# Causal mask of self attention by 32 by 32 array tiles, with new durations and priorities in the kernel's planner

**Profiler page.** How to read it: one execution, slowest core, us unless ns; L and a number is a source line. 1 busy time by engine, 2 the same in 40 slices (tenths; PEclk the granted TensorE clock), 3 DMA queues, 4 the chain that set the end, 5 groups by cost and what they waited for, 6 DMA issues and landing times.

```text
span 417.1 us, 11331 instructions
## 1 busy us (share of the span) xinstructions
PE 391.3 (94%) x3867; PEld 295.7 (71%) x3867; DVE 302.5 (73%) x985; ACT 288.5 (69%) x782; POOL 134.8 (32%) x193
## 2 busy tenths in 40 slices
PE   7898999999899999999997798999999999999994
PEld 5776787877667677767675455665668788888883
DVE  3976987777897878774672887887466876987661
ACT  4134848878689698987994676776874766667651
POOL 5403242032245353450012581434032334334220
PEclk9999999999999999996998999999999999999997
DMA  7977953442445411131002044346423222212101
GB/s 209 161 200 257 325 177 81 123 135 109 155 129 164 114 60 40 42 73 54 2 9 77 22 152 161 130 175 186 159 91 132 65 77 54 84 44 68 47 24 33
DMA packets 23207, 45.88 MB, mean 110 GB/s; under 512 B 2792, under 2 KB 14792, under 8 KB 23152
## 3 DMA queue, kind: packets, MB, share of 16 engines
q1 hardware_dynamic: 20704, 36.59, 29.0%
q0 software_dynamic: 2048, 7.34, 6.3%
q10 hardware_dynamic: 400, 1.22, 0.9%
HBM read 26.80 MB, written 18.35 MB: 108 GB/s over the span
## 4 chain that ended last, share of the span: by engine, by line
PE 65%; DVE 9%; DMA 8%; ACT 8%; issue 4%; SPq 3%; another core or an unknown queue 1%; POOL 1%; DVEq 0%; ACTq 0%; POOLq 0%
PE ps L830 48%; PE ps L833 17%; DMA wqm<-in_wrouter 5%; DMA kv<-kd_d,idk 2%; ACT sc L1586 2%; DVE sc L1254 2%; ACT pT L1594 1%; SPq L753 1%; DVE nms L1261 1%; ACT okb L1692 1%; DMA kd_d<-kd 1%; DVE y L1287 1%; DVE kd L1437 0%; DVE scs L1239 0%
## 5 line engine op out<-in xcount | busy, mean ns | idle before, releaser
L1254 DVE CUSTOM_DVE_ANT_0 sc<-ps,mkb 112x375 f32<-112x375 f32 x128 | 64.9, 543 | 22.1 <-PE ps L830 22.0
L1586 ACT ACTIVATE sc<-sc,nm 112x375 f32<-112x375 f32 x128 | 76.1, 612 | 3.9 <-DVE nm L1254 3.7
L830 PE MATMUL ps<-wm,xsT 128*128 x168 | 59.9, 492 | 2.5 <-DVE eti L1366 1.5
L833 PE MATMUL ps<-cst,sc 112*125 112x112 f32 x384 | 57.3, 286 | 3.6 <-ACT oT L1605 3.5
L833 PEld LDWEIGHTS ps<-cst,sc 112*125 112x125 f32 x384 | 49.4, 194 | 14.7 <-issue 4.4
L1594 ACT ACTIVATE pT<-ps 125x448 f32<-125x448 f32 x96 | 50.5, 551 | 3.6 <-PE ps L833 3.2
L830 PEld LDWEIGHTS ps<-wm,xsT 128*128 128x128 f32 x168 | 30.1, 190 | 21.9 <-issue 20.5
L1580 ACT ACTIVATE pT<-ps 112x448 f32<-112x448 f32 x32 | 16.8, 544 | 22.6 <-PE ps L833 22.2
L830 PE MATMUL ps<-cxT,cqT 32*112 32x375 f32 x256 | 29.2, 528 | 1.7 <-DVE nm L1254 1.2
L1261 DVE TENSOR_REDUCE nms<-ps 112x2 f32<-112x224 f32 x64 | 22.3, 382 | 10.1 <-PE ps L830 10.0
L1692 ACT ACTIVATE okb<-okb,sm 112x64 f32<-112x64 f32 x64 | 21.4, 336 | 9.1 <-DVE sm L1489 8.8
(11 more groups left out here) (234 smaller groups left out, 941.4 us busy)
## 6 DMA issues: line engine op xcount, KB each, us to landing
kd_d<-kd SPq DMA_DIRECT2D x21, 384.0 KB, 2.6
xs_d<-xs SPq DMA_DIRECT2D x8, 896.0 KB, 5.9
wm<-in_wmoe SPq DMA_DIRECT2D x8, 768.0 KB, 4.5
cxp<-in_ctx SPq DMA_DIRECT2D x8, 420.4 KB
cxT<-in_ctxT SPq DMA_DIRECT2D x32, 93.8 KB, 3.5
xs<-xs_d SPq DMA_DIRECT2D x21, 128.0 KB, 2.0
mki<-in_mask SPq DMA_DIRECT2D x8, 164.1 KB, 3.5
out<-xbo SPq DMA_DIRECT2D x8, 112.0 KB, 1.9
```

What stands on the lines that cost most here:

```text
L830: return e.matmul(o, l, r, start=start, stop=stop)
L833: return e.transpose(o, i, ident[0:n, 0:n])
L1254: e.tensor_tensor_reduce(sc[:, m % RS, j, :], ps[0:S, bk, 0:NK], mkb[:, b % 2, :], 1.0, 3e38, ALU.add, ALU.min, nm[:, m % RS, j:j + 1]).th ...
L1586: e.activation(sc[:, n % RS, j, :], sc[:, n % RS, j, :], ACT.Exp, bias=nm[:, n % RS, j:j + 1], scale=-1.0).then_inc(a_ex, 1)
```

**Old kernel.**

- median of 3 runs: 415.4 us (414.6 to 419.2)
- profiled execution: its time / its span: 418.94 us / 417.1 us
- mean granted TensorE clock: 0.982
- PE busy: 391.3 us (94%)
- PEld (weight loads) busy: 295.7 us (71%)
- DVE busy: 302.5 us (73%)
- ACT busy: 288.5 us (69%)
- POOL busy: 134.8 us (32%)
- chain that ended last: PE 65%, DVE 9%, DMA 8%, ACT 8%

**Computes.**

```python
q = (x @ Wq + bq).reshape(B, S, H, Dh).transpose(0, 2, 1, 3)
k = (x @ Wk + bk).reshape(B, S, H, Dh).transpose(0, 2, 1, 3)
v = (x @ Wv + bv).reshape(B, S, H, Dh).transpose(0, 2, 1, 3)
scores = jnp.einsum('bhqd,bhkd->bhqk', q, k) / jnp.sqrt(jnp.float32(Dh))
causal = jnp.tril(jnp.ones((S, S), dtype=bool))
scores = jnp.where(causal[None, None], scores, jnp.float32(-jnp.inf))
attn = jax.nn.softmax(scores, axis=-1)
h = jnp.einsum('bhqk,bhkd->bhqd', attn, v)
```

**Modification.** The mask of a self unit is written by 16 products of 32 by 32 array tiles (the last band of output rows is 16 high) instead of four of 112 by 112. Output rows go in four bands of 32, each with its own mask table for the 32 rows of its diagonal block of the identity; the table is held four times, so that for each bank j and band c the product uses the rows 32*((j + c) % 4) and the columns 32*c of the array. The constant grows from 112 to 448 columns, is loaded into the head of `wm`, which is free then, and cast to bf16 from there; the first later load now waits for that cast. In the planner, durations of five kinds of stage and two transfer times are changed, the planned switch of array tiling at the start of a self unit too, and nearly all offsets in `BIAS`, and with them the order of the stages on all engines and the PSUM banks. No other function changes.

```diff
-C_BD = C_CB + 112
+C_BD = C_CB + 448
...
 COST = {
-    "T": ... "idx": (0.48, 0.68) ... "Ss": (0.98, 1.15)
+    "T": ... "idx": (0.17, 0.24) ... "Ss": (0.8, 0.97)
-    "V": ... "consts": (0.5, 0.58)
+    "V": ... "consts": (0.8, 0.9)
-    "S": {"gx": (0.5, 0.5) ...
+    "S": {"gx": (0.85, 0.85) ...
 BIAS = {
-    "T": {"G": 487, "R": 371, "Sc": -32, "Ss": -2291, "at": -524, "cb": 1875, ...
+    "T": {"G": 111, "R": -464, "Sc": -2116, "Ss": -2525, "at": 122, "cb": 1566, ...
...
-SLACK = {"T": 0.15, "V": 0.06, "A": 0.07, "P": 2.2, "S": 0.0}
+SLACK = {"T": 0.14, "V": 0.09, "A": 0.0, "P": 1.91, "S": 0.0}
...
-STARTS = {"S": "row", "cross_q": "half", ...
+STARTS = {"S": "small", "cross_q": "half", ...
...
-    LANDS = {... "gx": 2.7, "gk": 3.3, ...
+    LANDS = {... "gx": 2.3, "gk": 4.2, ...
...
-        cst = sbuf(root, "cst", [128, C_BD])
+        cst = sbuf(root, "cst", [128, C_CB])
...
-        cmb = sbuf(att, "cmb", [S, 2, S], bf16)
+        cmb = sbuf(att, "cmb", [128, 4, S], bf16)
...
-            e.dma_start(cst[:, C_CB:C_CB + 112], consts[:, C_CB:C_CB + 112]).then_inc(l_cm, 16)
+            e.dma_start(wm[:, 0:C_BD - C_CB], consts[:, C_CB:C_BD]).then_inc(l_cm, 16)
...
                     if t == 0:
+                        e.wait_ge(v_cst, 3)
                         e.dma_start(wom[:, :, :], wo_moe).then_inc(l_wm[0], 16)
...
+            def lay(bks):
+
+                for j in range(4):
+                    for c in range(4):
+                        w = min(32, S - 32 * c)
+                        p = slice(32 * ((j + c) % 4), 32 * ((j + c) % 4) + w)
+                        mm(ps[32 * c:32 * c + w, bks[j], 0:2 * S].rearrange("p (a n) -> p a n", a=2), idb[p, p],
+                           cmb[p, c, :].unsqueeze(1).to_broadcast([w, 2, S]), True, False)
...
-                        for j in range(4):
-                            mm(ps[0:S, bks[j], 0:2 * S], idb[0:S, 0:S], cmb[:, :, :].rearrange("p a n -> p (a n)"), True, False)
+                        lay(bks)
...
-                    e.tensor_copy(cmb[:, :, :], cst[0:S, C_CB:C_CB + S].unsqueeze(1).to_broadcast([S, 2, S])
-                                  ).then_inc(v_cst, 1)
+                    e.tensor_copy(cmb[:, :, :], wm[:, 0:4 * S].rearrange("p (c n) -> p c n", c=4)).then_inc(v_cst, 1)
...
-    c[:, C_CB:C_CB + 112] = np.where(i[:, 0:112] > j, -1e30, 0.0)
+    for k in range(4):
+        c[:, C_CB + 112 * k:C_CB + 112 * k + 112] = np.where(i[:, 0:112] > 32 * k + j % 32, -1e30, 0.0)
```

More of the change, by code:

```diff
@@ L92 @@
         "stats1": (0.91, 0.88), "stats2": (0.84, 0.84), "xn0": (0.75, 0.73), "xn1": (0.76, 0.73)},
-    "S": {"gx": (0.5, 0.5), "zero": (0.45, 0.45), "later": (0.7, 0.7), "kd": (0.35, 0.35), "out": (0.3, 0.3), "ldmask": (0.75, 0.75), "ldctx": (0.35, 0.35), "ldctxT": (1.8, 1.8)},
+    "S": {"gx": (0.85, 0.85), "zero": (0.45, 0.45), "later": (0.7, 0.7), "kd": (0.35, 0.35), "out": (0.3, 0.3), "ldmask": (0.75, 0.75), "ldctx": (0.35, 0.35), "ldctxT": (1.8, 1.8)},
 }
 BIAS = {
[L96 to L100, removed]
[9 rows of a table removed]
-          "kTx": -322, "late": 340, "oTc": -333, "onT0": -1681, "ones": 63, "q": -1427, "qTx": 25, "qe": 3375,
-          "qgT": -1229, "qx": -218, "rwe": -259, "siT": 660, "sig": 1691, "sp": -144, "x": 1149, "xnT0": 52,
-          "xnT1": -577, "xps": 404, "yT": -531},
@@ L113 @@
[L113 to L116, removed]
+    "T": {"G": 111, "R": -464, "Sc": -2116, "Ss": -2525, "at": 122, "cb": 1566, "cnt": 1079, "combine0": 528,
+          "combine1": 891, "cross_q": -499, "fT": 80, "fo": 3879, "inf": 2659, "kTx": -4000, "logits": -1289,
+          "nrm0": 3802, "nrm1": 2, "okx1": -1120, "onT0": -438, "onT1": -216, "oproj0": 7, "oproj1": 1889,
+          "ovx0": -516, "ovx1": 215, "pb": 188, "pkf": 1730, "pvx": -1, "qTx": 3252, "qk": -7, "regs": 268,
+          "siT": 1266, "sta": 349, "stx": 953, "tm": -1978, "tpc": -600, "tqs": -2665, "v": 2010, "x": 611,
[8 rows of a table added]
@@ new lines @@
+    "A": {"cpc": 2130, "cross_q": 759, "dec": 3131, "dre": 28, "e": 511, "es": -2194, "exc": 2770, "fs": 67,
+          "kTx": -1119, "late": -93, "oTc": 339, "oTs": 182, "onT0": -2907, "onT1": 114, "ones": 1125, "q": -202,
+          "qTx": -632, "qe": 152, "qgT": 179, "qx": -487, "rwe": 456, "sig": -444, "sp": 1408, "x": 193, "xnT0": 19,
+          "xnT1": -331, "yT": 42},
+    "P": {"W": 2407, "bq": 17, "fold": 630, "foldq": 605, "gk": -44, "mkb": 267, "qTf": 1879, "qg": 2025, "qgf": -60,
+          "scatter": -536, "stats0": 21, "stats1": -69, "stats2": 3674, "xn0": -137, "xn1": -4},
@@ L117 @@
+    "S": {"gx": -335, "kd": 791, "later": 134, "ldctx": -102, "ldctxT": 636, "out": 965},
 }
-SLACK = {"T": 0.15, "V": 0.06, "A": 0.07, "P": 2.2, "S": 0.0}
+SLACK = {"T": 0.14, "V": 0.09, "A": 0.0, "P": 1.91, "S": 0.0}
 def kind(stage):
@@ L131, in kind @@
     return what
-STARTS = {"S": "row", "cross_q": "half", "stx": "wide", "at": "half", "tm": "half", "pv": "column"}
+STARTS = {"S": "small", "cross_q": "half", "stx": "wide", "at": "half", "tm": "half", "pv": "column"}
 ENDS = {"S": "row", "cross_q": "half", "stx": "wide", "at": "half", "tm": "half", "pv": "column"}
@@ L146 @@
            "VT": 0.146, "VV": 0.0, "PA": 0.1, "PT": 0.15}
-    LANDS = {"later": 8.0, "zero": 8.0, "gx": 2.7, "gk": 3.3, "scatter": 3.0, "kd": 2.5, "ldmask": 4.0, "ldctx": 3.0, "ldctxT": 4.0}
+    LANDS = {"later": 8.0, "zero": 8.0, "gx": 2.3, "gk": 4.2, "scatter": 3.0, "kd": 2.5, "ldmask": 4.0, "ldctx": 3.0, "ldctxT": 4.0}
     BOTH, SELF, CROSS = ("S", "max", "pv", "oT"), ("sb", "tq", "xp"), ("ex", "tp", "cp")
```

**After the run.** Change in run time: +1.9%.

| | before | after |
|---|---|---|
| median | 418.3 us (10 runs, 414.6 to 420.3) | 425.6 us (10 runs, 423.6 to 430.0) |
| ratio, with 95% interval | 1 | 1.0188 (1.0144 to 1.0233) |
| profiled execution: time / span | 418.94 / 417.1 us | 428.52 / 426.4 us |
| mean granted TensorE clock | 0.982 | 0.960 |
| PE busy | 391.3 us | 396.3 us |

The changed kernel is slower by 1.9%, about 7.9 us. The median before is that of ten runs taken beside the changed kernel; the 415.4 us known at the prediction were the first three of them. A ratio is of the executions in the faster state alone and a median of all of them, so the two can differ by some tenths of a per cent.

What follows compares the result with a forecast made beforehand. TensorE was taken to bound the kernel, busy for 391.3 of 417 us. From 415.4 us, less 2.4 (mask), plus 0.5 (start), less 0.5 (new order), it forecast 413.0 us, range 407.0 to 418.5.

Steps and rivals of the forecast that it cites:

- the term for the new order: Stage order on all engines: truer durations may win back one or two us of TensorE idle time; 0.5 us credited.
- the case for slower: Mask products issue bound at 30 ns or more save nothing; new order opens 4 us of routing waits: 419.5 us.
- The mask products: Self units on TensorE: 16 small products take 0.33 us instead of 0.48, saving 0.15 us per unit, 2.4 us in all.
- The issue rate of 26 ns: Self units: spacing per product read from 16 score product records; 16 mask products should take 0.25 to 0.45 us.
- The start: Mask load and cast before the first self unit: four times the data delays and doubles the cast; 0.5 us charged.

**Why the prediction was wrong.**

- **Main cause of the outcome: the new order of the stages, mostly through TensorE's clock.** The prediction credited the new order with 0.5 us on balance. With the planner's new numbers alone, and the old mask products, the kernel was 1.3% slower (0.6% to 2.0%). The new order puts TensorE's waits close together at 32 to 38 us (0.93, 1.37 and 0.49 us) and at 226 to 247 us (2.38, 1.63 and 1.07 us among others). Behind them the granted clock falls to 1.2 GHz, in all 34 us of half clock in the profiled execution against 15 us before. With idle products (19 that nothing reads) put into those waits, and all else as in the changed kernel, the clock stayed at 2.4 GHz there and the kernel took 420.3 us instead of 425.6, a ratio to the kernel before of 1.002 instead of 1.019: the fuller clock gave back 5 to 7 us.

- **How the loss divides, as far as the profiles show it.** The changed kernel's span is 9.3 us longer than that of the kernel before (426.4 against 417.1). TensorE's idle time grew by 4.3 us, and its busy time by 5.0 us, where the mask should have lowered it by about 3.8: so by estimate the other work took 8.8 us more, with 19 us more at half clock. The Trainium skill, "TensorE: Matmul & The Clock Gate", section "HAM oscillation — how this bites in real kernels", tells of a kernel whose TensorE goes back to half clock at each wait for a transfer, and puts the cost at half of the throttled time. By that rule the 19 us would be worth an estimated 9.5 us, and the 8.8 us agree. This is one execution of each; the waits and the clock were not measured one without the other, apart from the idle products.

- **The step of the prediction that failed** is the term for the new order, 0.5 us in its favour, both its size and its account. It was counted as idle time won or lost, "truer durations may win back one or two us", and the case for slower had 4 us of new waits in the routing stretch. That much idle time did come (4.3 us over the whole kernel), but no price was put on TensorE's work after a wait, and that was the larger part. The profile before already had it: its clock is 0.97 from 200 to 250 us, and there a wait of 2.17 us was followed by 24 records of the cross products in 1.35 us that take 0.78 us at full clock. The planner has no term for the clock either, so what its priorities reach in its own account says nothing of it. And the range had no room for it: it ended at 418.5 us, below even the prediction's own case for slower, 419.5 us. Of the 12.6 us between 413.0 and 425.6, 2.9 lie in the time of the kernel before, 415.4 us by three executions and 418.3 by ten.

- **The mask products: right in kind, the term too small.** 0.33 us for each unit was forecast, 0.24 us was measured against 0.48 before. The issue rate of 26 ns, taken from products of full length that share rows (0.66 less 0.26 us is 0.40 and not 0.41, which changes nothing), was no bound: sixteen products of 0.26 us each were over in 0.31 us, so some 3 ns lie between their starts. The saving on TensorE is 3.8 us instead of 2.4. With the new mask in the old order it is a real gain: 0.9945 of the kernel before (0.9894 to 0.9995), 2.3 us. With the new order it can't be seen, 425.6 us against 424.7 with the old mask products, and 420.3 against 420.0 with the idle products in the waits; so the forecast's gain from the mask did not come about either.

- **The start: about right.** The cast of four times the table took 0.39 us instead of 0.28 and began at 7.5 instead of 7.3 us, 0.3 us against the 0.5 charged; the first mask product began 0.14 us later. The wait of the cast for its load was 1.8 us in the changed kernel and 3.0 us with the new mask in the old order, but also 1.9 us with the small old table in the new order, so the size of the load alone doesn't set it.

- **What stays open.** Idle products bring the changed kernel back to the level of the kernel before, but the small mask products in the old order are better by 0.8% still (0.9945 against 1.0022, with intervals that overlap), some 3 us, and that although their mean clock over all executions is lower (0.982 against 0.992). The longer waits of the new order and the time of the idle products themselves are the likely reasons; neither was tried alone. Why the cheaper mask gains nothing in the new order was not found. Nor was it tried which of the planner's numbers moves the waits together. And the idle products show what a wait costs through the clock; they don't show that the waits could be avoided.

**What to carry to other kernels.**

A new order on an engine that is 94% busy isn't priced by its idle time alone: look in the profile at whether its waits fall close together, and count the work behind them at half clock, beside the idle time itself. Idle products in the waits are a cheap way to measure the clock's share; compare the clock of that kernel with the one before too, since they can lift it above that (0.992 against 0.983 here, over all executions). And give the range of a forecast room for its own case for slower. When a change brings a gain on one engine and a new plan together, run each alone, since here the gain was real (0.55%) and was covered by the loss that came with the plan: 2.4% with the new mask products (1.0188 / 0.9945), 1.3% with the old ones. Sixteen small products on sixteen different tiles of the array cost here about the duration of one; a distance of starts taken from products that share rows says nothing of them.

**What the runs showed of the hardware.**

- Sixteen bf16 products of 32 by 32 by 224 (four of them 16 by 16), on sixteen different tiles of the array, took 0.31 us together at full clock, at a duration of 0.251 to 0.266 us of one, and the next products began 0.24 us after the first. The Trainium skill, "TensorE: Matmul & The Clock Gate", section "The mechanism", gives the duration of one plus about 4 ns for each further tile; an estimate by it is 0.264 + 15 x 0.004 = 0.32 us, and the trace agrees.
- In the changed kernel TensorE's clock fell behind a stretch in which it was busy for 3.35 of 6 us, in waits of 0.5 to 1.4 us of which none was long, and stayed low for about 10 us although TensorE was busy for all of the 8 us from 38 to 46. With the same waits filled by products without use it did not fall.
- Executions of one and the same kernel differ in their clock, and their time goes with it. Of 32 executions of the kernel before beside the experiments, the ten with a mean clock of 0.989 to 0.991 took 416.0 us (median), and the eighteen with 0.977 to 0.982 took 419.2: 3.2 us for some 8 us more at half clock (twice 0.010 of 417), about 0.4 us for each.
- ScalarE and VectorE each sat idle for 2.0 to 2.7 us at the end of cross attention, with a releaser that the profile doesn't name; the wait of TensorE there (2.17 us before, 2.38 us after) hangs on it. It is in every run here, with the old order and the new; its cause was not tried.
